# A selective-scan layer with experts: the sum over states as accumulated transposes on TensorE, and the convolution's SiLUs in two sessions

## The edit

The sum over the states no longer multiplies the identity with the state: eight transposes (128x128, state as the stationary operand, identity moving) add into `y_ps`, so y comes out with tokens on partitions. The skip term is added in the same way, silu(z)'s projection is computed with tokens on partitions, and the stores of y go to DRAM in that layout (two DMAs a group, runs of 128 elements). The second stage transposes the gated sum back, 16 transposes a chunk, with four copies by ScalarE, and puts them and the projections between the pairs of experts. The SiLUs of the convolution, one session of four 1024-token activations at step 33 of a unit, become two sessions of four 512-token ones at steps 17 and 33, each with its table load.

```diff
 CONV_AT = (4, 7, 10, 13, 20, 23, 26, 29)
+SILU_AT = (17, 33)
 TURN_AT = 37
...
                     sp.wait_ge(y_taken, g + 1)
-                    sp.dma_start(y_dram[d][2 * c:2 * c + 2, :, m * T:(m + 1) * T].rearrange("h p n -> p h n"),
-                                 ys[:, g % 2, :].rearrange("p (h n) -> p h n", h=2)).then_inc(y_stored[g % 2], 16)
+                    for h in (0, 1):
+                        sp.dma_start(y_dram[d][2 * c + h].rearrange("p (t e) -> p t e", e=DI)[:, :, m * P:(m + 1) * P],
+                                     ys[:, g % 2, half(h)].rearrange("p (t e) -> p t e", e=P)).then_inc(y_stored[g % 2], 16)
...
                 store_y(GROUPS - 1)
-                sp.wait_ge(y_stored[0], 16 * (GROUPS // 2))
-                sp.wait_ge(y_stored[1], 16 * (GROUPS // 2))
+                sp.wait_ge(y_stored[0], 32 * (GROUPS // 2))
+                sp.wait_ge(y_stored[1], 32 * (GROUPS // 2))
                 sp.wait_ge(sz_stored, 16 * NCH)
...
                         freed(pe, ("turn", q, 1))
-                    at = (0 if kind == "xi" else DI) + m * P
                     for k in which:
-                        last = nc.tensor.matmul(bank(key)[:, :], w_in[:, k, at:at + P], xnT[:, k, :], start=(k == 0), stop=(k == KC - 1))
+                        if kind == "xi":
+                            last = nc.tensor.matmul(bank(key)[:, :], w_in[:, k, m * P:(m + 1) * P], xnT[:, k, :], start=(k == 0), stop=(k == KC - 1))
+                        else:
+                            last = nc.tensor.matmul(bank(key)[:, :], xnT[:, k, m * P:(m + 1) * P], w_in[:, k, DI:2 * DI], start=(k == 0), stop=(k == KC - 1))
                     if which[-1] == KC - 1:
...
                         claim(key)
-                        pe.wait_ge(xc_done, v + 1)
+                        pe.wait_ge(xc_done, 2 * v + 2)
                     for m in which:
...
                         wait(pe, y_taken, g)
-                    for h in (0, 1):
-                        last = nc.tensor.matmul(y_ps[:, half(h)], ident[:, :], state[:, r % RING, half(h)], start=(n == 0), stop=(n == NS - 1))
+                    for k in range(TC // P):
+                        last = nc.tensor.matmul(y_ps[:, k * P:(k + 1) * P], state[:, r % RING, k * P:(k + 1) * P], ident[:, :], is_transpose=True,
+                                                start=(n == 0 and k % TT == 0), stop=(n == NS - 1), skip_group_check=True)
                     last.then_inc(reduced, 1)
                 def add_skip(g):
                     pe.wait_ge(skip_made, g + 1)
-                    for h in (0, 1):
-                        nc.tensor.matmul(y_ps[:, half(h)], ident[:, :], ys[:, g % 2, half(h)], start=False, stop=False, skip_group_check=True)
+                    for k in range(TC // P):
+                        nc.tensor.matmul(y_ps[:, k * P:(k + 1) * P], ys[:, g % 2, k * P:(k + 1) * P], ident[:, :], is_transpose=True,
+                                         start=False, stop=False, skip_group_check=True)
...
-                def silu_xc(v, which):
+                def silu_xc(v, h, which):
                     d = unit_of(v)[2]
-                    freed(act, ("conv", v, 6))
-                    freed(act, ("conv", v, 7))
+                    freed(act, ("conv", v, CT * h + 2))
+                    freed(act, ("conv", v, CT * h + 3))
                     for m in which:
-                        last = nc.scalar.activation(xc[:, v % 2, m, :], xc[:, v % 2, m, :], ACT.Silu, bias=b_conv[:, d, m:m + 1])
+                        last = nc.scalar.activation(xc[:, v % 2, m, half(h)], xc[:, v % 2, m, half(h)], ACT.Silu, bias=b_conv[:, d, m:m + 1])
                     if which[-1] == CT - 1:
...
                     u, m = divmod(g, CT)
-                    act.wait_ge(xc_done, u + 1)
-                    wait(act, y_stored[g % 2], 16 * (g // 2))
+                    act.wait_ge(xc_done, 2 * u + 2)
+                    wait(act, y_stored[g % 2], 32 * (g // 2))
                     nc.scalar.activation(ys[:, g % 2, :], xc[:, u % 2, m, :], ACT.Copy, scale=skip[:, unit_of(u)[2], m:m + 1]).then_inc(skip_made, 1)
...
                     v, q, g, o = later(u), front_of(u), CT * u + j // NS, j % NS
-                    if s > 0 and (s - 1) // SPU % 2 == 0 and j not in (34, 35):
+                    if s > 0 and (s - 1) // SPU % 2 == 0 and j - 1 not in SILU_AT and j - 2 not in SILU_AT:
                         save_carry(s - 1)
...
                                 z_taken(q, m)
-                    if j == 33:
-                        if v is not None:
-                            silu_xc(v, (0, 1))
+                    if j in SILU_AT and v is not None:
+                        h = SILU_AT.index(j)
+                        silu_xc(v, h, (0, 1))
                         if u % 2 == 0:
                             save_carry(s)
-                        if v is not None:
-                            silu_xc(v, (2, 3))
+                        silu_xc(v, h, (2, 3))
                         if u % 2 == 0:
                             save_carry(s + 1)
-                        if v is not None:
-                            nc.scalar.preload_act_table_set(EXP_AND_LOG)
+                        nc.scalar.preload_act_table_set(EXP_AND_LOG)
                     if j == 10 and u + 3 < NCH:
...
                     z_taken(2, m)
-                silu_xc(0, (0, 1, 2, 3))
+                silu_xc(0, 0, (0, 1, 2, 3))
+                silu_xc(0, 1, (0, 1, 2, 3))
                 silu_z(2)
...
                     if v > 0:
-                        pool.wait_ge(xc_done, v)
+                        pool.wait_ge(xc_done, 2 * v)
                     nc.gpsimd.memset(win[:, h, :, at:at + HALO], 0.0).then_inc(edge_zeroed, 1)
...
                     pool.wait_ge(delta_ready, g + 1)
-                    pool.wait_ge(xc_done, u + 1)
+                    pool.wait_ge(xc_done, 2 * u + 2)
                     wait(pool, scan_done, NS * (g - 1))
...
         sz = sb("sz2", [P, 2, CT, T])
+        yT = sb("yT", [P, TT, CT, P])
         xr = sb("xr", [P, 2, TT, DM])
...
         gated = sem("gated")
+        turned = sem("turned2")
+        yT_taken = sem("yT_taken")
         proj_ready = sem("proj_ready")
...
         def _(pe):
-            def project(c, slot):
-
-                pe.wait_ge(gated, c + 1)
-                wait(pe, v_ready, 2 * c)
-                for t in range(TT):
-                    for k in range(CT):
-                        last = nc.tensor.matmul(pO[t // 2][:, (t % 2) * DM:(t % 2 + 1) * DM], yf[:, slot, k, t * P:(t + 1) * P], w_out[:, k, :],
-                                                start=(k == 0), stop=(k == CT - 1))
-                    if t % 2:
-                        last.then_inc(proj_ready, 1)
+            def turn(c, slot, t):
+
+                if t == 0:
+                    pe.wait_ge(gated, c + 1)
+                if t > 1:
+                    pe.wait_ge(yT_taken, TT * c + t - 1)
+                for k in range(CT):
+                    last = nc.tensor.transpose(pT[t % 2][:, k * P:(k + 1) * P], yf[:, slot, t, k * P:(k + 1) * P], ident[:, :])
+                last.then_inc(turned, 1)
+
+            def project(c, slot, t):
+
+                if t == 0:
+                    wait(pe, v_ready, 2 * c)
+                pe.wait_ge(yT_taken, TT * c + t + 1)
+                for k in range(CT):
+                    last = nc.tensor.matmul(pO[t // 2][:, (t % 2) * DM:(t % 2 + 1) * DM], yT[:, t, k, :], w_out[:, k, :],
+                                            start=(k == 0), stop=(k == CT - 1))
+                if t % 2:
+                    last.then_inc(proj_ready, 1)
...
                 more = exists(c, 1)
+                for t in range(TT):
+                    if more:
+                        turn(c + 1, 1 - slot, t)
+                    if t < TT - 1:
+                        pairs(c, slot, 0, range(t, t + 1))
+                    if more and t > 0:
+                        project(c + 1, 1 - slot, t - 1)
                 if more:
-                    project(c + 1, 1 - slot)
-                pairs(c, slot, 0)
+                    project(c + 1, 1 - slot, TT - 1)
+                pairs(c, slot, 0, range(TT - 1, TT))
...
             pe.wait_ge(made, 2)
-            project(0, 0)
+            turn(0, 0, 0)
+            for t in range(TT):
+                if t + 1 < TT:
+                    turn(0, 0, t + 1)
+                project(0, 0, t)
             transpose(0, 0)
             router(0, 0)
             run(pe, body)
         @block.scalar
         def _(act):
+            def turned_out(c, t):
+
+                act.wait_ge(turned, TT * c + t + 1)
+                nc.scalar.activation(yT[:, t, :, :].rearrange("p k n -> p (k n)"), pT[t % 2][:, :], ACT.Copy).then_inc(yT_taken, 1)
+
...
             def body(c, slot):
+                if exists(c, 1):
+                    for t in range(TT):
+                        turned_out(c + 1, t)
```

(2 more changed lines are left out.)

## The program it belongs to

```python
xn = x * rsqrt(mean(x * x) + EPS) * norm_w
xi, z = split(einsum('bld,ed->ble', xn, in_proj_w))
def _mamba_dir(xi, z, ...):
    xc = silu(_causal_dwconv(xi, conv_w, conv_b))            # 4 taps
    dt, Bm, Cm = split(einsum('bld,ed->ble', xc, xproj_w))   # 16, 16, 16
    delta = softplus(einsum('blr,dr->bld', dt, dtproj_w) + dtproj_b)
    A = -exp(A_log)
    def step(h, inp):
        h = exp(dlt[:, :, None] * A) * h + (dlt * xt)[:, :, None] * bt[:, None, :]
        return (h, einsum('bdn,bn->bd', h, ct))              # the sum over states
    y = scan(step) + Dp * xc
    return y * silu(z)
y = 0.5 * y_f + 0.5 * y_b[:, ::-1]
x = layernorm(x + einsum('bld,ed->ble', y, out_proj_w) + x)
x = layernorm(x + moe(x))    # sum over 8 experts of combine_w[t, e] * (x[t] @ expert_w[e] + expert_b[e])
```

## The kernel as it stood

| | |
|---|---|
| median of three runs | 4543.51 us (4536.4 to 4544.27) |
| the profiled execution's own time | 4546.19 us, span 4544.4 us |
| granted clock of TensorE, mean | 0.945 of full speed |
| TensorE busy | 3963.9 us (87%) |
| VectorE busy | 4050.9 us (89%) |
| ScalarE busy | 2146.3 us (47%) |
| GpSimd busy | 3529.4 us (78%) |
| DMA | 262616 packets, 822.31 MB |

### One profiled run, no edit

One profiled execution on the slowest core, in us unless ns is written; L12 is line 12 of the kernel. 1 busy time (PEld: TensorE's weight loads), 2 busy tenths in 40 slices (PEclk: granted clock), 3 DMA queues, 4 the chain that ended last, 5 costly groups with the idle time before them and its releaser, 6 DMA issues. The chain is left out here.

```text
span 4544.4 us, 35311 instructions
## 1 busy us (share of the span) xinstructions
PE 3963.9 (87%) x9971; PEld 1713.6 (38%) x10112; DVE 4050.9 (89%) x3419; ACT 2146.3 (47%) x2860; POOL 3529.4 (78%) x1573
## 2 busy tenths in 40 slices
PE   7888898889898989898999899988888775999998
PEld 3333333333333333333333333333333223555554
DVE  1799999999999999999999999999999994777776
ACT  4565556555655565556555655554555430000000
POOL 0799999999999989998999899999999992322220
PEclk9899999999999999999999999999999997999999
DMA  4556565656565656565656565655555554212120
GB/s 129 178 196 217 196 217 195 218 195 218 196 217 195 219 194 217 196 221 192 217 196 222 191 213 196 219 195 198 201 202 186 189 186 158 111 74 111 74 79 14
DMA packets 262616, 822.31 MB, mean 181 GB/s; under 512 B 29704, under 2 KB 56848, under 8 KB 254256
## 3 DMA queue, kind: packets, MB, share of 16 engines
q1 hardware_dynamic: 262448, 820.35, 53.1%
HBM read 742.66 MB, written 77.59 MB: 180 GB/s over the span
## 5 line engine op out<-in xcount | busy, mean ns | idle before, releaser
L974 POOL TENSOR_TENSOR state<-state,c_sb 128x1024 f32<-128x1024 f32 x1024 | 2448.4, 2409 | 291.6 <-ACT carry L715 174.1
L485 PE MATMUL y_ps<-state,ident 128*128 128x512 f32 x4096 | 2005.1, 616 | 73.4 <-ACT ys L707 51.2
L701 ACT ACTIVATE decay<-delta,neg_a 128x1024 f32<-128x1024 f32 x832 | 946.6, 1139 | 599.2 <-DVE state L890 540.5
L485 PEld LDWEIGHTS y_ps<-state,ident 128*128 128x128 f32 x4096 | 793.5, 197 | 1086.7 <-issue 932.7
L869 DVE TENSOR_TENSOR u_ps<-dx,u_ps 128x1024 f32<-128x1024 f32 x832 | 1007.2, 1211 | 51.5 <-PE u_ps L474 51.5
L890 DVE TENSOR_TENSOR_SCAN state<-decay,carry,u_ps 128x1024 f32<-128x1024 f32 x416 | 976.3, 2347 | 14.8
L890 DVE TENSOR_TENSOR_SCAN state<-decay,u_ps 128x1024 f32<-128x1024 f32 x416 | 951.3, 2287 | 14.4
L474 PE MATMUL u_ps<-parts,row_sel 128*128 128x512 bf16 x1539 | 490.8, 395 | 356.6 <-DVE state L890 326.9
L1237 PE MATMUL pE<-w_exp,x1T 128*128 128x512 f32 x1024 | 481.2, 622 | 52.4 <-DVE v L1401 52.4
L474 PEld LDWEIGHTS u_ps<-parts,row_sel 128*128 128x128 bf16 x1664 | 134.6, 99 | 928.4 <-DVE state L890 626.7
L1171 POOL TENSOR_SCALAR rs<-mv 128x4 f32<-128x4 f32 x32 | 7.4, 230 | 583.2 <-DVE mv L1317 583.2
(11 more groups left out here) (111 smaller groups left out, 3321.8 us busy)
## 6 DMA issues: line engine op xcount, KB each, us to landing
c_sb<-bc_rows SPq DMA_DIRECT2D x1024, 512.0 KB, 5.9
decay<-bc_rows SPq DMA_DIRECT2D x192, 512.0 KB, 3.8
y_dir<-ys SPq DMA_DIRECT2D x64, 512.0 KB, 6.8
win<-xi_all SPq DMA_DIRECT2D x24, 1030.0 KB, 7.8
xi_all<-xi_out SPq DMA_DIRECT2D x16, 1024.0 KB, 10.2
silu_z<-sz SPq DMA_DIRECT2D x16, 1024.0 KB, 7.6
yf<-y_dir SPq DMA_DIRECT2D x16, 1024.0 KB, 4.9
yb<-y_dir SPq DMA_DIRECT2D x16, 1024.0 KB, 7.1
```

Source lines behind the costliest of these rows:

```text
L485: last = nc.tensor.matmul(y_ps[:, half(h)], ident[:, :], state[:, r % RING, half(h)], start=(n == 0), stop=(n == NS - 1))
L701: nc.scalar.activation(decay[:, s % DECAYS, :], delta[:, g % 2, :], ACT.Exp, scale=neg_a[:, unit_of(u)[2], m, n:n + 1]).then_inc(decay_rea ...
L974: nc.gpsimd.tensor_tensor(out=state[:, s % RING, :], in0=state[:, s % RING, :], in1=c_sb[:, s % CRING, :], op=ALU.mult).then_inc(hc_ready, 1)
```

## A guess before measuring

VectorE was taken to bound the scan of states and TensorE the experts' stage. From 4543.5 us, minus 75 for the scan plus 30 for the experts gave about 4498; the prediction was 4495 us, range 4435 to 4630.

## Timing with the edit

Slower: a run takes 1.4% more time than it did.

The changed kernel takes 4603.36 us (median of four runs, 4601.97 to 4604.69), the kernel before 4540.78 us on the same chip. The ratio is 1.0138, 95% interval 1.0121 to 1.0156.

The account below looks back on a forecast made before the run.

Parts of the forecast that it names:

- VectorE sets the pace of the scan stage, and its idle time is all there is to gain: Scan of states: VectorE busy 1931.9 of 2000 us; its idle 68.1 us is all that can be given back.
- The lighter TensorE spares VectorE's waits for the spread of B: Scan of states: of VectorE's idle time, 22.7 us per 2000 waited for TensorE's spread of B.
- The shorter SiLU sessions spare part of the waits for ScalarE: Scan of states: part of at least 17.6 us of decay waits spared, despite one more pair of table loads per unit.
- the 65 to 80 us forecast for the stage: Scan of states: 35 to 45 us off per 2000 us, so 65 to 80 us over 3700 us of scanning.
- The second stage is bound by TensorE, its 16 transposes a chunk add 25 to 35 us, and the weaving may fill its waits: Experts' stage: TensorE busy 496.6 of 544 us; transposes 47 us for 16 chunks, partly filling 45.9 us of waits; cost 25 to 35.
- The clock may fall and cost over 200 us: Scan of states: clock falls towards 1.2 GHz, TensorE needs 4.5 us a step; about 4780 us; slower overall had chance 0.25.

## Review

### Why the prediction was wrong

The prediction was 4495 us (4435 to 4630), faster with a chance of 0.67; the kernel got slower, 4603.4 us. The main cause is the order of TensorE's work in the second stage: three expert pairs were put ahead of the end of the projection. With the very same instructions in a block instead (all turns and projections first, then the pairs) the kernel took 4532.5 us, 71 us less and 0.2% under the kernel before.

**VectorE sets the pace of the scan stage, and its idle time is all there is to gain: right.** VectorE was idle 68.1 of 2000 us before and 58.6 after, and the stage moved by 15.6 us of 3609, although the sum over states takes TensorE 40% less time.

**The lighter TensorE spares VectorE's waits for the spread of B: right, and near the size forecast.** These waits were 22.7 us in 2000, some 41 us over the stage, and fell to 5.1 in 2000. With one session of SiLUs the change shortens the scan stage from 3609.2 to 3574.1 us; with two, the transposes alone take it from 3646.5 to 3593.6 us.

**The shorter SiLU sessions spare part of the waits for ScalarE: the step that failed in the scan stage.** They cost 20 us with transposes and 37 with matmuls. VectorE's waits for decays stayed (48.7 us before, 43.0 after), divided over 28 places instead of 15, and others came: TensorE waited 33.8 us for ScalarE ahead of the convolution (0.2 before), and VectorE 10.5 us for GpSimd. The place is the cost, not the table loads: with the first session at step 25 instead of 17, with as many table loads, the whole kernel took 4559.0 us instead of 4603.4, and the scan stage was 55.6 us shorter than in the kernel before. Step 17 stands right ahead of the softplus pieces of steps 18 to 20; that these are what it delays was not tested alone. So the 65 to 80 us forecast for the stage became 15.6: 35 from the transposes, minus 20 for the place of the session.

**The second stage is bound by TensorE, its 16 transposes a chunk add 25 to 35 us, and the weaving may fill its waits: the step that failed most.** The stage lost 68 us. The price of the turns themselves was near (2.46 us of TensorE a chunk, 2.9 forecast from transposes that ran partly at the lower clock, 345 ns each and not 276), but a busy share of 91% was read as a bound. A chunk was set by a chain: the end of the projection, VectorE's residual and moments, GpSimd's gate of 9.0 us, and VectorE's norm, which can't end before that gate (1652 ns for an instruction that takes 409 without it). The chain takes 14 to 15 us, and what counts is how much TensorE has to do meanwhile: 12.6 us before the change, 7.4 us after (at the upper clock), since 5.2 us of pairs stood ahead. So the weaving did not fill waits but made them: one of 3.55 us in the chunk before, two of 3.64 and 2.15 us after. A chunk got some 4.5 us longer: 2.0 of waits (39.5 us in eleven chunks became 62.0) and 2.3 in which TensorE was busier (466.1 us became 491.6), with the turns and with expert pairs that ran more often at the lower clock (625 ns a record became 634); 68 us in all. Five runs bear on it. In a block the same turns cost nothing on balance (a chunk of 45.09 us against 45.11 before, and 45.17 with the turns left out). They stood ahead of the chain there and not beside it; TensorE waited 31.6 us in eleven chunks instead of 39.5, and as its clock more often stayed up behind the shorter wait (in 7 of 13 chunks, before in none), an expert record took 602 ns on average instead of 625. Taking the first pairs' products earlier on VectorE removed the wait at the fourth pair, and the time stayed at 4608.7 us, as the same time was then spent behind the norm. With GpSimd's gate held back until the norm was through, the kernel took 4555.3 us, and with this and the earlier products together 4474.6 us, TensorE busy without a gap.

**The clock may fall and cost over 200 us: half right.** The granted clock fell in the scan stage, from 0.95 to 0.88 and to 0.81 at its end, but TensorE's lighter work left room for it: putting the matmuls back restored the clock to 0.95 and made the kernel 48 us slower. In the second stage it did cost time, as it fell behind TensorE's waits: four expert records took up to 3.8 us there instead of 1.9. The loss was on the side that the forecast gave 0.25, by another way.

### What to carry to other kernels

A busy share of 90% is not a bound: look at the engine's longest wait in a period, follow the chain that ends it, and ask how much of the engine's work runs while that chain does. Moving 5.2 us of work a chunk ahead of the chain cost 4.6 us a chunk here; putting more work beside the chain was not tried. Interleaving is no gain by itself: with the chain in place it cost 71 us, and whether it beats the block once the chain is short no run here shows. Where a batch of work stands between an engine's steps can matter more than how large it is (44 us between step 25 and step 17 for the same session of SiLUs). And a norm on VectorE doesn't belong beside a large elementwise operation on GpSimd: letting GpSimd wait until the norm was through took 48 us off the changed kernel.

### What the runs showed of the hardware

- VectorE's scalar subtract and multiply of 128x256 fp32 takes 407 to 410 ns alone and 1607 to 2510 ns on average beside GpSimd's elementwise sum and product of 128x2048, its last of four ending 0.8 us after them in the chunks shown; GpSimd's own time hardly changed with it (4.50 to 4.53 us each).
- fp32 transposes of 128x128 can be added in PSUM, and eight in a row take 1.04 us at the full clock and 1.9 us at the lower (timeline of the scan stage: 1.04 us at 3708 us, 1.91 us at 3722 us).
- TensorE's granted clock fell to 0.81 in a stretch with TensorE busy 69% of the time, mostly with transposes, where with matmuls in their place it was 0.93 to 0.95 at a busy share of 84%; which of the two, transposes or the lower share, brought it down is open.
- Four expert records behind a wait took 3.4 to 3.8 us in all 13 chunks of the kernel before (waits of 3.5 to 3.8 us) and 3.5 to 3.6 us in all 12 chunks behind waits of 7.75 us (the changed kernel with the first pairs' products taken earlier). Behind waits of 2.6 us (the block) they took 1.98 us in 7 of 13 chunks, and behind waits of 2.15 to 2.17 us in the changed kernel 1.98 us in 5 of 8 and 3.6 to 3.7 in the other three. So a length of wait alone does not say what the clock does: behind waits of 3.63 and 3.64 us in the changed kernel the same four took from 1.98 to 3.78 us.
